# Adding the experts' results in DRAM: two sums in place of four rows per token

## What was changed

The scatter adds its rows to `result_sums0` (even experts) or `result_sums1` (odd experts) in DRAM, in the row of the token. Slots without a token are no longer dropped: VectorE clips their index to one of 640 spare rows behind the N rows. The zeroing covers the two sums (2 x 2 MB and the spare rows) in place of 8 MB. The last stage loads the even sum in 4 transfers once the even scatters have landed, the odd sum in 8 once the odd ones have, and VectorE adds both to `x_all`, four token tiles at a time; TensorE and ScalarE no longer add. Each of the 8 stores now covers four token tiles.

```diff
-        "pair": ((p[:, None, None] * (N // P) + np.arange(N // P)[None, :, None]) * TOPK + np.arange(TOPK)).reshape(P, -1),
+        "pair": np.repeat(p[:, None] * (N // P) + np.arange(N // P)[None, :], TOPK, 1),
+        "spare": N + np.arange(cap // P) * P + p[:, None],
...
-            for b in range(2):
-                sp.wait_ge(y_sent[b], 16 * ST * (NE // 2))
-            sp.wait_ge(S.zeroed, 16 * NZERO)
...
-            for q in range(NR // 2):
-                load_results(q)
...
+            sp.wait_ge(S.zeroed, 16 * NSUM * (NZERO + 1))
+            sp.wait_ge(y_sent[0], 16 * ST * (NE // 2))
+            for i in range(NM // 2):
+                sp.dma_start(sums[:, 0, 8 * i:8 * i + 8].rearrange("p t d -> p (t d)"),
+                             sums_v[0][:, 8 * i * D:(8 * i + 8) * D]).then_inc(even_arrived[i], 16)
+            sp.wait_ge(y_sent[1], 16 * ST * (NE // 2))
+            for i in range(NM):
+                sp.dma_start(sums[:, 1, 4 * i:4 * i + 4].rearrange("p t d -> p (t d)"),
+                             sums_v[1][:, 4 * i * D:(4 * i + 4) * D]).then_inc(odd_arrived[i], 16)
...
                 for j in range(ST):
                     g.indirect_dma_start(
-                        out=pairs_d, out_offset=bass.IndirectOffsetOnAxis(ap=yidx[:, c, j:j + 1], axis=0),
-                        in_=yout[:, c, j, :], in_offset=None, bounds_check=N * TOPK - 1,
-                        oob_is_err=False).then_inc(y_sent[c], 16)
+                        out=sums_d[c], out_offset=bass.IndirectOffsetOnAxis(ap=yidx[:, c, j:j + 1], axis=0),
+                        in_=yout[:, c, j, :], in_offset=None, bounds_check=N + cap - 1,
+                        compute_op=ALU.add).then_inc(y_sent[c], 16)
...
+            for m in range(NM):
+                act.wait_ge(S.summed, NM + m + 1)
+                act.dma_start(out_v[:, 4 * m:4 * m + 4, :], x_all[:, 4 * m:4 * m + 4, :]).then_inc(S.stored, 16)
...
+            def add_sums(b, m):
+                if b == 0:
+                    dve.wait_ge(even_arrived[m // 2], 16)
+                    dve.wait_ge(S.sh_added, m + 1)
+                else:
+                    dve.wait_ge(odd_arrived[m], 16)
+                    dve.wait_ge(S.summed, m + 1)
+                xs = x_all[:, 4 * m:4 * m + 4, :]
+                v.tensor_tensor(xs, xs, sums[:, b, 4 * m:4 * m + 4, :], ALU.add).then_inc(S.summed, 1)
...
-                    v.tensor_copy(ypair[:, en.b], xg[:, en.b, :, D:ROW]).then_inc(S.ypair_ready, 1)
+                    v.tensor_tensor(ypair[:, en.b, :, 0], xg[:, en.b, :, D], spare, ALU.min).then_inc(S.place_ready, 1)
+                    v.tensor_copy(ypair[:, en.b, :, 1], xg[:, en.b, :, D + 1]).then_inc(S.ypair_ready, 1)
```

More of the change, by code:

```diff
@@ L102, in block_kernel @@
     EARLY = 6
[L104 to L110, removed]
     GROUPS = ((0, 2), (2, 4), (4, 12), (12, 20), (20, 28), (28, 32))
@@ L120, in block_kernel @@
     NB = 3
-    NZERO = 8
+    NSUM = 2
+    NZERO = 2
     FILL_ROWS = (0, 64, P)
@@ L132, in block_kernel @@
     slots_d = nc.dram_tensor("expert_slots", [NSLOT, ROW], F32, kind="Internal").ap()
-    pairs_d = nc.dram_tensor("pair_results", [N * TOPK, D], F32, kind="Internal").ap()
+    sums_d = [nc.dram_tensor(f"result_sums{b}", [N + cap, D], F32, kind="Internal").ap() for b in range(NSUM)]
     q_d = nc.dram_tensor("rotated_queries", [NP, NPART, DH, NS, NG * PW], BF16, kind="Internal").ap()
@@ L137, in block_kernel @@
     slots_v = slots_d.rearrange("(e p j) c -> e p (j c)", p=P, j=ST)
-    pairs_v = pairs_d.rearrange("(p t k) d -> t p (k d)", p=P, k=TOPK)
+    sums_v = [s[0:N].rearrange("(p t) d -> p (t d)", p=P) for s in sums_d]
     with ExitStack() as ctx:
@@ L162, in block_kernel @@
         pair = field("pair")
+        spare = field("spare")
         wqkv = sb("wqkv", [P, 3 * D])
@@ L256, in block_kernel @@
         yout = sb("yout", [P, 2, ST, D])
-        rload = sb("rload", [P, NR, TOPK, D])
-        results = [rload[:, 2 * c:2 * c + 2] for c in range(NR // 2)]
+        sums = sb("sums", [P, NSUM, NT, D])
         names = """const_loaded tab_loaded x_first x_next x_loaded wqkv_loaded attn_w_loaded w_loaded cent_loaded fill_done zero_done
@@ L266, in block_kernel @@
         pos_read slots slot_ready sh_gu sh_act sh_mul sh_down sh_added
-        xgT_done xgT_hi xgT_lo wgu_hi wgu_lo gu_done h_act h_mul down_done y_evac ypair_ready ysend_ready yidx_ready half_sum comb_step sum_done sum_out stored""".split()
+        xgT_done xgT_hi xgT_lo wgu_hi wgu_lo gu_done h_act h_mul down_done y_evac place_ready ypair_ready ysend_ready yidx_ready summed stored""".split()
         S = namedtuple("Semaphores", names)(*[sem(n) for n in names])
@@ L275, in block_kernel @@
         y_sent = [sem(f"y_sent{b}") for b in range(2)]
-        r_arrived = [sem(f"r_arrived{b}") for b in range(NR // 2)]
+        even_arrived = [sem(f"even_arrived{i}") for i in range(NM // 2)]
+        odd_arrived = [sem(f"odd_arrived{i}") for i in range(NM)]
         def wait(eng, s, value):
@@ L332, in load_slots, with zero_sums @@
                 sp.dma_start(xg[:, c].rearrange("p j c -> p (j c)"), slots_v[e]).then_inc(xg_arrived[c], 16)
-            def zero_pairs(i):
-                per = NT // NZERO
-                sp.dma_start(pairs_d.rearrange("(p t k) d -> p t (k d)", p=P, k=TOPK)[:, i * per:(i + 1) * per],
+            def zero_sums(i):
+                b, part = i // NZERO, i % NZERO
+                per = NT // NZERO // TOPK
+                sp.dma_start(sums_v[b].rearrange("p (t c) -> p t c", c=TOPK * D)[:, part * per:(part + 1) * per],
                              zero[:, :].unsqueeze(1).broadcast_to([P, per, TOPK * D])).then_inc(S.zeroed, 16)
+                if part == 0:
+                    sp.dma_start(sums_d[b][N:N + cap].rearrange("(p r) d -> p r d", p=P), zero[:, 0:D].unsqueeze(1).broadcast_to([P, ST, D])).then_inc(S.zeroed, 16)
             def fill_slots(piece):
@@ L377, in _ @@
                     fill_slots(FIRST_FILLS + m)
-                elif FIRST_FILLS + m < 2 * NFILL + NZERO:
+                elif FIRST_FILLS + m < 2 * NFILL + NSUM * NZERO:
                     if FIRST_FILLS + m == 2 * NFILL:
                         sp.wait_ge(S.zero_done, 1)
-                    zero_pairs(FIRST_FILLS + m - 2 * NFILL)
+                    zero_sums(FIRST_FILLS + m - 2 * NFILL)
                 if m == NX:
@@ L594, in _ @@
             attention_steps(step)
-            pool.wait_ge(S.zeroed, 16 * NZERO)
+            pool.wait_ge(S.zeroed, 16 * NSUM * (NZERO + 1))
             def scatter(e, c, half, more, products):
                 if more:
+                    pool.wait_ge(S.place_ready, e + 2)
                     pool.wait_ge(S.ypair_ready, e + 2)
@@ L615, in scatter @@
                     g.indirect_dma_start(
-                        out=pairs_d, out_offset=bass.IndirectOffsetOnAxis(ap=yidx[:, c, j:j + 1], axis=0),
-                        in_=yout[:, c, j, :], in_offset=None, bounds_check=N * TOPK - 1,
-                        oob_is_err=False).then_inc(y_sent[c], 16)
+                        out=sums_d[c], out_offset=bass.IndirectOffsetOnAxis(ap=yidx[:, c, j:j + 1], axis=0),
+                        in_=yout[:, c, j, :], in_offset=None, bounds_check=N + cap - 1,
+                        compute_op=ALU.add).then_inc(y_sent[c], 16)
+            pool.wait_ge(S.place_ready, 1)
             pool.wait_ge(S.ypair_ready, 1)
@@ L801, in _ @@
                 shared_silu(m)
[L803 to L813, removed]
+            for m in range(NM):
+                act.wait_ge(S.summed, NM + m + 1)
+                act.dma_start(out_v[:, 4 * m:4 * m + 4, :], x_all[:, 4 * m:4 * m + 4, :]).then_inc(S.stored, 16)
+            act.wait_ge(S.stored, 16 * NM)
         @block.tensor
@@ L1146, in _ @@
             shared_down(NM - 1)
[L1148 to L1157, removed]
         @block.vector
@@ L1509, in _ @@
                 shared_product(m)
[L1510 to L1514, removed]
+            for m in range(NM):
+                if m == 3 or m == 6:
+                    shared_add(EARLY + m // 3 - 1)
+                add_sums(0, m)
+            for m in range(NM):
+                add_sums(1, m)
 _INS = ["L0_attn_x", "L0_attn_Wqkv", "L0_attn_Wout", "L0_ffn_group_centroids", "L0_ffn_expert_centroids",
```

## The computation

```python
capacity = max(1, int(N / E * K * CAP_FACTOR))          # 640
buf = jnp.zeros((E + 1, capacity, d)).at[e_s, p_s].set(xf[tok])[:E]
h = silu(einsum('ecd,edh->ech', buf, wg)) * einsum('ecd,edh->ech', buf, wu)
out_e = einsum('ech,ehd->ecd', h, wd)
gathered = out_e[flat_e, jnp.minimum(pos, capacity - 1)]
contrib = gathered * (flat_g * keep)[:, None]
routed = zeros_like(xf).at[tok].add(contrib)
return x + shared + routed
```

## Baseline

| what | value |
|---|---|
| time, median of 3 | 675.91 us (675.12 to 676.7) |
| the profiled execution's own time | 676.14 us |
| its span | 673.8 us |
| PE busy | 529.3 us (79%) |
| DVE busy | 424.6 us (63%) |
| POOL (GpSimd) busy | 355.1 us (53%) |
| first and last scatter of results issued | 403.3 and 641.2 us |

### Profiler output for the unedited kernel

How to read it: one execution, slowest core, us unless ns; L and a number is a source line. 1 busy time by engine, 2 the same in 40 slices (tenths; PEclk the granted TensorE clock), 3 DMA queues, 4 the chain that set the end, 5 groups by cost and what they waited for, 6 DMA issues and landing times.

```text
span 673.8 us, 20641 instructions
## 1 busy us (share of the span) xinstructions
PE 529.3 (79%) x7427; PEld 429.3 (64%) x7427; DVE 424.6 (63%) x1252; ACT 325.7 (48%) x830; POOL 355.1 (53%) x457
## 2 busy tenths in 40 slices
PE   2448798889778888777758898888898888887665
PEld 1225576657555566555535698888888888877353
DVE  4765579698787788866545575556555655552155
ACT  4315577567566666655533254444444544443200
POOL 7210103565555566656767206766766676666710
PEclk9968999898898899989868999999999999998778
DMA  9889778766666657510000134333434433431079
GB/s 291 213 233 237 205 204 228 214 191 196 195 192 172 182 146 201 129 31 22 17 11 8 54 115 150 103 114 99 136 108 133 148 129 126 136 91 40 10 288 340
DMA packets 78649, 98.33 MB, mean 146 GB/s; under 512 B 11329, under 2 KB 59231, under 8 KB 78448
## 3 DMA queue, kind: packets, MB, share of 16 engines
q1 hardware_dynamic: 64512, 82.91, 42.1%
q0 software_dynamic: 9216, 12.02, 5.5%
q10 hardware_dynamic: 4848, 2.40, 1.2%
HBM read 50.00 MB, written 54.30 MB: 155 GB/s over the span
## 4 chain that ended last, share of the span: by engine, by line
PE 19%; issue 14%; POOL 13%; DMA 8%; ACT 3%; DVE 3%; POOLq 1%; SPq 0%; ACTq 0%; DVEq 0%
POOL pair_results L615 7%; PE banks L1104 6%; PE banks L1130 5%; DMA pair_results<-yout,yidx 5%; POOL expert_slots L480 3%; DMA rload<-pair_results 3%; ACT yout L796 2%; PE banks L844 2%; PE banks L831 1%; PE banks L833 1%; PE banks L1115 1%; POOL pout L526 1%; PE banks L921 1%; POOL oh L498 0%; SPq L426 0%
## 5 line engine op out<-in xcount | busy, mean ns | idle before, releaser
L615 POOL DMA_INDIRECT pair_results<-yout,yidx x160 | 155.8, 974 | 76.7 <-issue 38.2
L480 POOL DMA_INDIRECT expert_slots<-xfe,sidx x128 | 126.3, 987 | 103.0 <-issue 30.9
L1104 PE MATMUL banks<-xgT_parts,wgu_parts 128*128 128x320 f32 x768 | 128.2, 316 | 0.0
L1478 DVE TENSOR_TENSOR hact<-hact,banks 128x320 f32<-128x320 f32 x128 | 59.6, 486 | 90.2 <-ACT hact L775 90.2
L1104 PEld LDWEIGHTS banks<-xgT_parts,wgu_parts 128*128 128x128 f32 x768 | 113.4, 189 | 0.2
L1130 PE MATMUL banks<-wdn,hact 128*128 128x128 f32 x640 | 81.0, 283 | 28.9 <-ACT yout L796 28.9
L662 ACT ACTIVATE pt<-banks 128x512 f32<-128x512 f32 x128 | 69.4, 594 | 63.9 <-PE banks L902 63.4
L1130 PEld LDWEIGHTS banks<-wdn,hact 128*128 128x128 f32 x640 | 75.3, 194 | 36.5 <-ACT yout L796 32.0
L1218 DVE TENSOR_REDUCE mx<-banks 128x8 f32<-128x1024 f32 x64 | 78.1, 1221 | 29.9 <-PE banks L871 29.3
L775 ACT ACTIVATE hact<-banks 128x320 f32<-128x320 f32 x128 | 53.8, 454 | 85.0 <-PE banks L1104 82.5
L796 ACT ACTIVATE yout<-banks,ysend 128x128 f32<-128x128 f32 x160 | 44.7, 372 | 56.5 <-DMA pair_results<-yout,yidx 56.5
(11 more groups left out here) (157 smaller groups left out, 998.6 us busy)
## 6 DMA issues: line engine op xcount, KB each, us to landing
expert_slots<-xg SPq DMA_DIRECT2D x8, 1300.0 KB, 9.5
xg<-expert_slots SPq DMA_DIRECT2D x32, 325.0 KB, 2.9
pair_results<-zero SPq DMA_DIRECT2D x8, 1024.0 KB, 7.8
rload<-pair_results SPq DMA_DIRECT2D x16, 512.0 KB, 9.4
kS<-rotated_keys SPq DMA_DIRECT2D x32, 240.0 KB
qS<-rotated_queries SPq DMA_DIRECT2D x32, 192.0 KB
wgu<-in_L_ffn_wg_dram SPq DMA_DIRECT2D x32, 128.0 KB
wgu<-in_L_ffn_wu_dram SPq DMA_DIRECT2D x32, 128.0 KB
```

The lines of the kernel that those rows point to most:

```text
L480: g.indirect_dma_start(out=slots_d, out_offset=bass.IndirectOffsetOnAxis(ap=sidx[:, m % NB, j, k:k + 1], axis=0), in_=xfe[:, m % NB, j, k, ...
L615: g.indirect_dma_start(out=pairs_d, out_offset=bass.IndirectOffsetOnAxis(ap=yidx[:, c, j:j + 1], axis=0), in_=yout[:, c, j, :], in_offset= ...
L1104: last = mm(bank[2 + 2 * w + h][:, 0:CH], wgu_parts[:, e.b, wp, w, h * P:(h + 1) * P], xgT_parts[:, e.b, xp, ch * CH:(ch + 1) * CH], start ...
L1478: v.tensor_tensor(hs, hs, bank[4 + h][:, 0:CH], ALU.mult).then_inc(S.h_mul, 1)
```

## Timing with the edit

Slower: a run takes 12.5% more time than it did.

The change made the kernel slower: 761.49 us (median of 10 runs, 755.05 to 766.05) against 675.83 us (10 runs), a ratio of 1.1253 with a 95% interval of 1.1209 to 1.1298. The forecast was 666 us. The profiled execution has a span of 756.4 us against 673.8 us.

What follows compares the result with a forecast made beforehand. The prediction took the tail as bound by moving 8.4 MB and the loop by its chain through the scatter's landing. From 675.9 us it took 17 off for the tail and added 7.5 for landings: 666 us, between 655 and 695.

Steps and rivals of the forecast that it cites:

- GpSimd's issue, 974 ns, was taken as unchanged: Expert loop: each of GpSimd's 160 scatter issues would still take 974 ns.
- every 0.1 us more per issue would cost up to 16 us: Expert loop: GpSimd has little idle time left, so 0.1 us more per issue would cost up to 16 us.
- a later landing returns in each of some 15 rounds: Expert loop's chain: an adding scatter lands 0.5 us later in each of some 15 rounds, 7.5 us back.
- The spare rows: Expert loop: unused slots, dropped before, are added into spare rows; counted within the landing's 0.5 us more.
- The tail, a gain of 17 us: After the last scatter: only the odd sum, 2.1 MB, waits; end at 656 to 657 us instead of 673.8.
- fewer zero writes change next to nothing: Zeroing of the scatter's destination: fewer writes would change next to nothing in the time.
- The rival that was called strongest: Expert loop: landing 2 us later or GpSimd 0.2 us more each loses about 30 us; 689 us; slower overall 0.38.

Runs made afterwards that it cites:

- the padded ones: Changed kernel with a plain scatter and a GpSimd memset behind each issue, of 640 elements per partition (746.31 us) or 780 (763.64 us).

## Review

### Why the prediction was wrong

The main cause of the outcome is GpSimd's time per issue. A scatter that adds takes GpSimd 1.54 us (median; 1.60 in the mean) where a plain one takes 0.97, and 160 of them stand in the loop over experts. The loop grew from 237.9 to 337.2 us, and 160 times the 0.63 us that the mean issue grew are 101 us. The rest of GpSimd's stream did not grow: the time of the loop that lies outside its issues is 82.9 us in the changed kernel and 83.2 us in the kernel before. With plain transfers and a GpSimd memset behind each that brought the issues to the same rate, one per 1.91 us, the loop took 339.2 us and the kernel 763.6 us; the changed kernel took 761.5 us.

The steps of the prediction, one by one:

- **GpSimd's issue, 974 ns, was taken as unchanged: this step failed.** It was taken over from plain scatters, though no row of the trace had an adding one. With everything of the change but the adding, the kernel took 658.3 us at 0.97 us per issue; with the adding alone put into the old kernel it took 776.7 us at 1.54 us per issue.
- **That every 0.1 us more per issue would cost up to 16 us** was right, and is a lower limit as well: 0.51 us more per issue lengthened the loop by 83.6 us. But GpSimd was read as an engine with a little idle time, 28 of every 40 us busy. It had next to none. Between its issues lie 0.30 us, and 1.3 to 1.4 us from the end of an expert's last issue to the next expert's first, in which the index is copied and cast. These gaps stay nearly as they are when the issue grows (as a rule 1.3 to 1.5 us in the changed kernel, and 1.3 us beside the memset in the padded ones): they belong to its stream and can't take anything in.
- **That a later landing returns in each of some 15 rounds** failed. On the chain a landing, counted from the start of the issue, took 1.0 us longer in the mean (3.2 against 2.2 us), more than the 0.5 that was assumed; 0.57 us of it is the longer issue itself. But the plain scatter at the same rate of issues, with landings of 2.2 us, was no faster (763.6 against 761.5 us). That the chain of waits showed landings all the same may mean that GpSimd's stream and the path through the landing, ScalarE and TensorE were close to each other, which wasn't measured; a wait on the chain is no proof that its length sets the period.
- **The spare rows,** to which the slots without a token are now sent, were put to the cost of the landing. They cost nothing that shows: with these slots dropped an adding issue took 1.54 us, with all rows sent 1.54 us.
- **The tail, a gain of 17 us,** had the right mechanism and was too large: from the last issue to the end it shrank from 32.6 to 19.6 us, by 13.0. Between its loads and its last add it went as assumed: the first part of the odd sum came 2.9 us after its load was sent (some 3 were assumed), and the last add began 6.7 us later (6.5 were assumed). But the loads of the odd sum start 3.5 us after the last issue, where the loads of before started 2.1 us after it, and the kernel ends 5.8 us after the end of its last add (750.6 to 756.4), where before it ended 2.8 us after it (671.0 to 673.8). The 3.5 us are hardly more than the 3.2 us that an adding scatter takes to land in the loop. Adding is not all that can delay these loads: with the plain scatter in the changed kernel, which lands within 2.2 us in the loop, they started 4.4 us after the last issue, and 2.3 us in the two padded kernels. In these three kernels the delay is longer the later the loads of the even sum went out (4.8 us ahead of the last issue with 4.4 us, 8.0 and 8.4 with 2.3), which fits loads that hold up the last scatter; that wasn't tried. Why the end after the last add is longer is open.
- **That fewer zero writes change next to nothing** seems to have been wrong. The first scatter of results started at 397.5 to 401.0 us in the four kernels that zero the two sums, less than 5 MB, and at 403.3 and 407.5 us in the two that zero the 8 MB of before. In the stretch from 125 to 255 us, in which the zeroing is sent, the granted clock was 1.00 in three of the first and 0.96 in the fourth, whose scatter started at 401.0 us, and 0.95 and 0.93 in the two others. No run changed the zeroing alone, so its cause is open.
- **The rival that was called strongest,** a landing 2 us later or 0.2 us more of GpSimd per issue, with 689 us, named the right thing as one of two, but too small; it was 0.57 us (median) to 0.63 us (mean) per issue and 761 us. The range ended at 695 us.

On why the issue grows, the Trainium skill, DMA: Bandwidth & Descriptors, section "SWDGE vs HWDGE vs iDMA", says that an accumulate goes through the software DGE alone, where a core of GpSimd computes the descriptors. The trace agrees as far as it goes: an adding issue left 143 or 144 packets in the records and a plain one 32, and the 1.54 us did not change between 73 and 127 rows of data. That the longer list is what takes GpSimd the 0.57 us is argued and not shown.

### What to carry to other kernels

Before work is moved into the transfers of an engine that issues them by software, measure one such issue: what the bytes saved later bring (13.0 us in the tail here) is little against 160 issues that each take 0.57 us more. Whether an engine has slack is read from its stream between two rounds, start to start, and not from its busy share: small gaps that stay the same at any load are a part of its work. A padding instruction behind each issue is a cheap test of which engine sets a loop, and it tells its time from the latency of its transfers.

### What the runs showed of the hardware that was not expected

Adding in a transfer costs the issuing engine: 1.54 us against 0.97 us per indirect transfer of up to 128 rows of 512 bytes, the same whether 73 or 127 rows went out, and 144 packets against 32. From the start of the last issue to the landing it was 1.0 us more on the chain (3.2 against 2.2 us, means of the pieces between 430 and 620 us), of which the longer issue itself is 0.57 us.

Some adding issues take longer still, up to 2.05 us; that is the distance from the median, 1544 ns, to the mean, 1602 ns, and 160 times it are 9 us. Such an issue beside VectorE's work in the changed kernel, timeline:

```profile
519.74 0.68 DVE L1466 TENSOR_TENSOR wgu_parts<-wgu,wgu_parts 128x512 fp32r<-128x512 f32 x1
...
519.98 1.86 POOL L605 DMA_INDIRECT result_sums<-yout,yidx  x1 [0.30 <-DVE hact L1446]
...
541.55 0.69 DVE L1466 TENSOR_TENSOR wgu_parts<-wgu,wgu_parts 128x512 fp32r<-128x512 f32 x1
541.65 2.01 POOL L605 DMA_INDIRECT result_sums<-yout,yidx  x1 [0.31 <-issue]
```

Both began while VectorE subtracted two tiles from SBUF, with 0.44 and 0.59 us of that instruction left, and are 0.32 and 0.47 us longer than the median. So it is with all 24 issues of the changed kernel that took more than 1.65 us: 22 began during this subtraction and two during the add of a sum to `x_all`, which reads two tiles from SBUF as well. Beside any other work of VectorE no issue took longer than 1.6 us. The Trainium skill, SBUF — State Buffer, section "Who interferes with whom", says that a VectorE instruction with two SBUF inputs contends with a GpSimd instruction that reads SBUF; these rows agree with it (the issue's index, `yidx`, lies in SBUF), and no run took the subtraction away.

TensorE's clock fell with the slower loop. The stretch from 420 to 620 us of the changed kernel (length, busy us of PE, PEld, DVE, ACT and POOL, granted clock, DMA share, GB/s):

```profile
420.00:620.00 200.00, 151.26 (x907) 146.38 (x907) 81.69 (x205) 64.73 (x188) 157.30 (x130) 0.82 0.55 99
```

And of the kernel with the plain scatter into the sums:

```profile
420.00:620.00 200.00, 170.92 (x1277) 163.54 (x1275) 109.72 (x279) 90.47 (x264) 139.03 (x186) 1.00 0.41 132
```

TensorE does fewer matmuls in the same time and waits more between them, and a part of its work runs at the lower of its two levels, so the mean granted clock is 0.82 and not 1.00. The lower clock is not what lengthened the loop: a longer wait for TensorE would stand between GpSimd's issues, and the time there did not grow (82.9 us in the whole loop, 83.2 us before).
